# Sorted experts: the order of stores, ranks and slots, and four PSUM banks for three normalisations

## The chip, the cores and the metric

One NeuronCore of a Trainium2 chip runs the whole program as one launch. The metric is the device time of an execution in microseconds (us), the median of several executions. Five engines work side by side: TensorE (PE, its weight loads shown as PEld), VectorE (DVE), ScalarE (ACT), GpSimd (POOL) and SyncE (SP). SP issues most of the DMAs, POOL issues the indirect ones (gathers and scatters by an index), and each of the two handles its own instructions strictly in order: an instruction that waits holds up all that stand behind it.

## The reference, cut to what matters

The program is a block of six layers on 1024 tokens of 512 features (16 x 64 tokens). Each layer is normalised and added to the residual `x`; the last one is a mixture of eight experts of which each token uses two, with a shared expert for all tokens.

```python
def _L1_ffn_ref(x, gate_w, gate_b, W1, W2, W3, Ws1, Ws2, Ws3):
    logits = xt @ gate_w.T
    scores = jax.nn.softmax(logits.astype(jnp.float32), axis=-1)
    biased = scores + gate_b
    _, idx = jax.lax.top_k(biased, TOPK)                  # TOPK = 2 of E = 8
    weights = jnp.take_along_axis(scores, idx, axis=1).astype(x.dtype)
    dw = jnp.zeros((T, E), x.dtype).at[jnp.arange(T)[:, None], idx].add(weights)
    h = jax.nn.silu(jnp.einsum('td,eid->tei', xt, W1)) * jnp.einsum('td,eid->tei', xt, W3)
    y = jnp.einsum('tei,edi,te->td', h, W2, dw)
    z = jax.nn.silu(xt @ Ws1.T) * (xt @ Ws3.T) @ Ws2.T
    return (y + z).reshape(B, S, D)
...
x = x + _L0_xattn_ref(_layernorm(x, axis=-1), ctx_2048, ctx_2048, ...)   # phase a
x = x + _L0_attn_ref(_layernorm(x, axis=-1), ...)                        # phase b
x = x + _L0_ffn_ref(_layernorm(x, axis=-1), ...)                         # phase c
x = x + _L1_xattn_ref(_layernorm(x, axis=-1), ctx_2048, ...)             # phase c
x = x + _L1_attn_ref(_layernorm(x, axis=-1), ...)                        # phase e
x = x + _L1_ffn_ref(_layernorm(x, axis=-1), ...)                         # phase f
```

## The kernel before, in words

The layers are phases a, b, c, e and f, one after the other with a barrier of all engines between them. The tokens are held as NP = 8 tiles of P = 128 rows. There is no scheduler: each phase writes out the instructions of each engine by hand, in order, and semaphores (`wait_ge`, `then_inc`) hold the engines together. Products that need full precision split both operands into a high part (rounded by ACT) and a low part (the rest, by DVE), and TensorE makes three matmuls of 512 columns from them (`product`, line 1992).

**The normalisation.** `Norm` opens the phases b, c, e and f. DVE scales each of the eight tiles to `xn` (line 105), TensorE transposes it in four pieces into a PSUM bank (line 142), and ACT and DVE copy the bank to `xnT` (lines 130 and 122); in phase f ACT writes the high part of every tile, and DVE the low part `xnL` (line 118). Two banks are used in turn, so the transposes of tile p wait until tile p-2 has been copied. Phase c transposes nothing. In b and e `xn` has two slots, in f all eight.

**Phase f, up to the tiles.** After the normalisation come the logits of the gate (24 matmuls) and their transposes. DVE chooses two experts for each token (`gate`), which ends with the matrix `mk` (line 1800). TensorE counts ranks from `mk` (`rank`, lines 2009 to 2016) and DVE makes of them `slots`, the row of each token and choice in a list sorted by expert, and `wix`, the expert of each tile of that list (`place`, lines 1808 to 1823). TensorE works on the shared expert meanwhile: `shared_up` for four units, `shared_down` for two halves. POOL waits for `slots` and issues 16 scatters of `xn` to `x_slots` in memory (line 1759); among them, and behind them, stand the gathers of expert weights (line 1754).

**Phase f, the tiles.** The sorted list has NT = 23 tiles of 128 rows. For each tile t, POOL gathers the weights of its expert (128 rows of 3072 floats, 1.57 MB) into one of three slots of `exp.raw`, SP loads the tile's tokens (256 KB) into one of three slots of `xg` (line 1719), TensorE transposes them (line 2059), ACT and DVE split tokens and weights into high and low parts (lines 1926, 1848, 723 and 731), TensorE makes 12 matmuls up and 6 down, ACT unloads the result to one of three slots of `yb` (line 1949), and SP stores it (line 1723). The engines run this as a pipeline: in round t TensorE is at the up products of tile t, the transposes of tile t+2 and the down products of tile t-1; ACT and DVE split the weights of tile t+2 (up) and of tile t+1 (down). The gather of a tile waits until DVE has split the last third of the weights of the tile three before it, which had its slot. SP's part is this:

```python
sp.wait_ge(s_scat, 16 * 2 * NP)
for t in range(3):
    load_tile(t)
for t in range(NT):
    if t + 3 < NT:
        load_tile(t + 3)    # waits: tile t's tokens have been transposed
    store_tile(t)           # waits: ACT has unloaded tile t's result
```

Behind the last store POOL gathers the results back per token (line 1771), DVE adds them to the residual with their weights (line 1902), and SP writes the output.

Of the kernel before, what the change touches and what calls it, by code (L numbers as in the profile page):

```python
# [4 lines left out]
F32 = mybir.dt.float32  # L5
# [3 lines left out]
ALU = mybir.AluOpType  # L9
# [3 lines left out]
P = 128  # L13
B, T, D = 16, 64, 512
# [56 lines left out]

class Norm:

    def __init__(self, ph, g, ring, transposed=True, split=False, keep=False):
        self.g, self.ring = g, ring
        self.keep = keep or not transposed
        self.xn = ph.sb("xn", [P, NP if self.keep else 2, D])

        self.xnT = ph.sb("xnT", [P, KC, NP * P], F32R if split else F32) if transposed else None
        self.xnL = ph.sb("xnL", [P, KC, NP * P], F32R) if split else None
        self.mv = ph.sb("mv", [P, NP, 2])
        self.sd, self.rstd = ph.sb("sd", [P, NP]), ph.sb("rstd", [P, NP])
        self.s_stat, self.s_sd, self.s_rstd = ph.sem("stats"), ph.sem("sd"), ph.sem("rstd")
        self.s_xn, self.s_xnt = ph.sem("xn"), ph.sem("xnT_psum")
        self.s_xnc = [ph.sem(f"xnT{i}") for i in range(2)]
        self.s_xnl = ph.sem("xnL")

    def vector(self, nc, dve):  # L90

        for p in range(NP):
            nc.vector.bn_aggr(self.mv[:, p, :], self.g.st[:, p, :]).then_inc(self.s_stat, 1)
        dve.wait_ge(self.s_stat, NP)
        nc.vector.tensor_scalar(self.sd[:], self.mv[:, :, 1], LN_EPS, None, ALU.add).then_inc(self.s_stat, 1)
        dve.wait_ge(self.s_sd, 1)
        nc.vector.reciprocal(self.rstd[:], self.sd[:]).then_inc(self.s_rstd, 1)
        dve.wait_ge(self.s_rstd, 1)
        for p in range(NP):
            slot = p  # L100
            if not self.keep:
                slot = p % 2
                if p >= 2:
                    dve.wait_ge(self.s_xnt, p - 1)
            nc.vector.tensor_scalar(self.xn[:, slot, :], self.g.X[:, p, :], self.mv[:, p, 0:1], self.rstd[:, p:p + 1],
                                    ALU.subtract, ALU.mult).then_inc(self.s_xn, 1)
            if self.xnT is not None and p >= 1:
                self.vector_copy(nc, dve, p - 1)
        if self.xnT is not None:
            self.vector_copy(nc, dve, NP - 1)  # L110

    def vector_copy(self, nc, dve, p):

        cols = slice(p * P, (p + 1) * P)
        bank = self.ring[p % 2][:].rearrange("p (k n) -> p k n", k=KC)
        if self.xnL is not None:
            dve.wait_ge(self.s_xnc[p % 2], p // 2 + 1)
            nc.vector.tensor_tensor(self.xnL[:, :, cols], bank, self.xnT[:, :, cols].bitcast(F32), ALU.subtract)\
                .then_inc(self.s_xnl, 1)
        elif p % 2 == 1:  # L120
            dve.wait_ge(self.s_xnt, p + 1)
            nc.vector.tensor_copy(self.xnT[:, :, cols], bank).then_inc(self.s_xnc[1], 1)

    def scalar(self, nc, act):
        act.wait_ge(self.s_stat, NP + 1)
        nc.scalar.activation(self.sd[:], self.sd[:], ACT.Sqrt).then_inc(self.s_sd, 1)
        if self.xnT is not None:
            for p in range(0, NP, 2 if self.xnL is None else 1):
                act.wait_ge(self.s_xnt, p + 1)
                nc.scalar.activation(self.xnT[:, :, p * P:(p + 1) * P],  # L130
                                     self.ring[p % 2][:].rearrange("p (k n) -> p k n", k=KC), ACT.Copy)\
                    .then_inc(self.s_xnc[p % 2], 1)

    def tensor(self, nc, pe):
        for p in range(NP):
            pe.wait_ge(self.s_xn, p + 1)
            if p >= 2:
                pe.wait_ge(self.s_xnc[p % 2], p // 2)
                if self.xnL is not None:
                    pe.wait_ge(self.s_xnl, p - 1)  # L140
            for k in range(KC):
                last = nc.tensor.transpose(self.ring[p % 2][:, k * P:(k + 1) * P],  # L142
                                           self.xn[:, p if self.keep else p % 2, k * P:(k + 1) * P], self.g.ident[:])
# [538 lines left out]
class Experts:  # L682

    def __init__(self, nc, xs):
        self.ph = ph = Phase(nc, "exp")
        sb, sem = ph.sb, ph.sem
        self.NE, self.IC, self.RS = NE, 2, 3
        self.EW = EW = 2 * KC * 256 + self.IC * D
        self.raw = sb("raw", [P, self.RS, EW])
# [13 lines left out]
        sp.dma_start(self.gb[:], w["gate_b"].to_broadcast([P, self.NE])).then_inc(self.s_gw, 16)  # L703

    def load_shared(self, sp, w):
        sp.dma_start(self.raw[:, 0, :], w["shared"]).then_inc(self.s_shared, 16)

    def gate_high(self, nc, act):
        act.wait_ge(self.s_gw, 32)
# [6 lines left out]
    def high(self, nc, act, n, c):  # L716
        if c == 0:
            if n == 0:
                act.wait_ge(self.s_shared, 16)
            else:  # L720
                act.wait_ge(self.s_raw[n % self.RS], 16 * len(range(n, 0, -self.RS)))
        cols = slice(c * 1024, c * 1024 + 1024)
        nc.scalar.activation(self.wh[:, n % 2, cols], self.raw[:, n % self.RS, cols], ACT.Copy)            .then_inc(self.s_uh if c < 2 else self.s_dh, 1)  # L723

    def low(self, nc, dve, n, c):
        if c < 2:
            dve.wait_ge(self.s_uh, 2 * n + c + 1)
        else:
            dve.wait_ge(self.s_dh, n + 1)
        cols = slice(c * 1024, c * 1024 + 1024)  # L730
        nc.vector.tensor_tensor(self.wl[:, n % 2, cols], self.raw[:, n % self.RS, cols],  # L731
                                self.wh[:, n % 2, cols].bitcast(F32), ALU.subtract)            .then_inc(self.s_ul if c < 2 else self.s_dl, 1)


def phase_b(nc, g, w, tern):
# [13 lines left out]
    sc = [ps(f"sc{i}", [P, 512]) for i in range(2)]  # L749
    ring = [ps(f"ring{i}", [P, 512]) for i in range(2)]  # L750
    av = [ps(f"av{i}", [P, 512]) for i in range(2)]
    norm = Norm(ph, g, ring)
    tern.scratch(ph)


# [572 lines left out]
def phase_e(nc, g, w, exp):  # L1328
# [20 lines left out]
    pq, pk = ps("q", [P, 512]), ps("kv", [P, 512])  # L1349
    ring = [ps(f"ring{i}", [P, 512]) for i in range(2)]  # L1350
    pS = ps("Sp", [P, 4, 512])
    norm = Norm(ph, g, ring)
    s_w, s_wo, s_rope, s_m0, s_m = sem("wqkv"), sem("wo"), sem("rope"), sem("mask_zero"), sem("mask")
    s_d, s_z = sem("dve_chain"), sem("vb_zero")
    s_pj, s_pq, s_pkv, s_v, s_qr, s_qt, s_qc = (sem(n) for n in ("proj_psum", "q_read", "kv_read", "v", "rotated", "qkT_psum", "qkT"))
# [300 lines left out]
def phase_f(nc, g, w, exp, out, stored):  # L1656
# [21 lines left out]
    sa = sb("sa", [P, 2, 512])  # L1678
    hp = sb("hp", [P, 2, 512])
    hh, hl = sb("hh", [P, 2, IC, 512], F32R), sb("hl", [P, 2, IC, 512], F32R)  # L1680
    xg = sb("xg", [P, 3, D])
    xh, xl = sb("xh", [P, 2, KC, P], F32R), sb("xl", [P, 2, KC, P], F32R)
    yb = sb("yb", [P, 3, D])
    pa = [ps(f"a{i}", [P, 512]) for i in range(2)]
    pb = [ps(f"b{i}", [P, 512]) for i in range(2)]
    py = [ps(f"y{i}", [P, 512]) for i in range(4)]
    norm = Norm(ph, g, pa, split=True, keep=True)
    yg = [t[:].rearrange("p k n -> p (k n)").bitcast(F32).rearrange("p (a n) -> p a n", n=D)
          for t in (norm.xnT, norm.xnL)]
    ys = nc.dram_tensor("y_slots", [NT * P, D], F32, kind="Internal").ap()  # L1690
# [22 lines left out]
    with nc.Block() as block:  # L1713
        @block.sync
        def _(sp):
# [9 lines left out]
            sp.wait_ge(s_scat, 16 * 2 * NP)  # L1725
            for t in range(3):
                load_tile(t)
            for t in range(NT):
                if t + 3 < NT:
                    load_tile(t + 3)  # L1730
                store_tile(t)
            o = out.rearrange("(a b) t n -> (b t) a n", b=2)
            for lo, n in ((0, 4), (4, 2), (6, 1), (7, 1)):
                sp.wait_ge(s_c, 2 * (lo + n))
# [4 lines left out]
        def _(pool):  # L1739
# [10 lines left out]
            def gather_weights(t):  # L1750
                n = t + 1
                if n >= RS:
                    pool.wait_ge(s_dl, n - RS + 1)
                pool.indirect_dma_start(exp.raw[:, n % RS, :], None, w["experts"],
                                        bass.IndirectOffsetOnAxis(ap=wix[:, t:t + 1], axis=0)).then_inc(s_raw[n % RS], 16)

            pool.wait_ge(s_slot, 1)
# [17 lines left out]
        def _(dve):  # L1775
# [94 lines left out]
            for h in range(2):  # L1870
                V.tensor_copy(lgT[:, 512 * h:512 * h + 512], py[h][0:NE, :]).then_inc(s_ltc, 1)
            gate()
            shared_product(0)
            place()
            for u in range(1, NU):
                shared_product(u)
            add_shared(0)
            add_shared(1)
# [107 lines left out]
        def _(pe):  # L1986
# [115 lines left out]
            norm.tensor(nc, pe)  # L2102
            logits()
            shared_up(0)
            shared_up(1)
            rank()
            shared_up(2)
            shared_down(0)
            shared_up(3)
# [99 lines left out]
```

## Time and profile before

| what | value |
|---|---|
| time, median of 3 executions | 1222.93 us (1219.56 to 1223.91) |
| time of the profiled execution | 1230.79 us |
| its span, first to last instruction | 1229.0 us |
| granted TensorE clock over the span | 0.905 |
| busy share of the span: PE, DVE, ACT, POOL | 81%, 50%, 36%, 10% |

The profiled execution took 1.79 us more than its span, and 7.9 us more than the median. Phase f begins at 940 us of the span, its first tile is transposed at 1013 us, the last one's tokens at 1180 us, and the last store is issued at 1196 us. The busy shares are means over phases with different limits, so they say little about phase f; there the views of a stretch and the chain of waits are to be read.

### The profile page before, as it was taken

How to read it: one execution, taken by the hardware profiler on the slowest of the kernel's cores; microseconds unless marked ns; L12 is line 12 of the kernel's file. 1: busy time of each engine (PE TensorE's matmuls, PEld its weight loads, DVE VectorE, ACT ScalarE, POOL GpSimd, SP SyncE). 2: the span in 40 equal slices, each digit the busy share in tenths (PEclk: the TensorE clock that was granted, in tenths of full speed). 3: DMA queues.
4: the chain of work that ended last, by engine and by line, in shares of the span. 5: the costliest groups of instructions: out<-in, count | busy, mean ns of one | idle time of the engine just before them, and what ended most of it. 6: DMA issues, size and time to landing. Idle time of an engine off the chain costs nothing. (4 is left out here: it accounts for less than half of the span.)

```text
span 1229.0 us, 13747 instructions
## 1 busy us (share of the span) xinstructions
PE 990.9 (81%) x5070; PEld 569.8 (46%) x5070; DVE 620.5 (50%) x1292; ACT 443.8 (36%) x720; POOL 120.5 (10%) x145
## 2 busy tenths in 40 slices
PE   1799999999489999999967763799976956777770
PEld 0333333333157766666623331565553645655550
DVE  4122222222423553553358896598994436666643
ACT  1100000001245554443358772233432215565540
POOL 2300000000200000000010036100000050111105
PEclk9899999999779999999979887779997887888895
DMA  7989999992150130000060000300000085777736
GB/s 288 417 340 410 393 390 391 389 370 108 51 224 1 69 138 1 1 1 1 1 259 1 1 1 0 139 1 1 1 1 1 11 311 186 271 273 265 271 123 205
DMA packets 30402, 193.66 MB, mean 158 GB/s; under 512 B 5007, under 2 KB 5007, under 8 KB 20480
## 3 DMA queue, kind: packets, MB, share of 16 engines
q1 hardware_dynamic: 23328, 148.03, 30.8%
q0 software_dynamic: 5872, 44.57, 10.1%
q8 instruction: 41, 0.67, 0.2%
q10 hardware_dynamic: 1136, 0.18, 0.1%
q14 instruction: 25, 0.20, 0.0%
HBM read 174.28 MB, written 18.36 MB: 157 GB/s over the span
## 5 line engine op out<-in xcount | busy, mean ns | idle before, releaser
L612 PE MATMUL a_en<-a_ctT,a_xnT 128*64 128x512 f32 x384 | 92.5, 625 | 8.4 <-ACT a_xnT L548 8.4
L655 PE MATMUL a_out<-a_ctx,a_a 128*64 128x512 f32 (+1 forms) x416 | 91.0, 594 | 0.0
L731 DVE TENSOR_TENSOR exp_wl<-exp_raw,exp_wh 128x1024 fp32r<-128x1024 f32 x72 | 85.8, 1222 | 9.5 <-ACT exp_wh L723 9.2
L817 DVE TENSOR_REDUCE b_nmax<-b_sc 128x1 f32<-128x512 f32 x64 | 44.2, 691 | 69.4 <-PE b_sc L926 69.4
L723 ACT ACTIVATE exp_wh<-exp_raw 128x1024 fp32r<-128x1024 f32 x72 | 73.0, 1052 | 2.3 <-DMA exp_raw<-in_experts,f_wix 2.3
L944 PEld LDWEIGHTS b_av<-b_vT,b_wT 128*128 128x128 f32 x512 | 62.7, 193 | 22.6 <-ACT b_wT L870 18.7
L944 PE MATMUL b_av<-b_vT,b_wT 128*128 128x64 f32 x512 | 71.2, 283 | 0.0
L863 ACT ACTIVATE b_wts<-b_sc,b_nmax 128x512 f32<-128x512 f32 x64 | 44.0, 688 | 62.9 <-DVE b_nmax L817 62.9
L2059 PE MATMUL f_a<-ident,f_xg 128*128 128x128 f32 x92 | 18.1, 329 | 50.9 <-DMA f_xg<-x_slots 50.8
L558 ACT ACTIVATE a_E<-a_en,a_nmax 128x1601 f32<-128x1601 f32 x8 | 12.8, 1597 | 126.9 <-DVE a_nmax L465 121.9
L642 PE MATMUL a_wsb<-a_ctx,a_wz 128*32 128x512 f32 (+1 forms) x416 | 57.9, 596 | 0.8 <-ACT a_wrow_out L565 0.8
L655 PEld LDWEIGHTS a_out<-a_ctx,a_a 128*64 128x64 f32 (+1 forms) x416 | 29.2, 137 | 61.5 <-issue 61.5
L492 DVE SCALAR_TENSOR_TENSOR a_xt<-a_xt,a_vec,a_out 128x512 f32<-128x512 f32 x8 | 6.0, 747 | 94.2 <-PE a_out L655 94.2
L612 PEld LDWEIGHTS a_en<-a_ctT,a_xnT 128*64 128x64 f32 x384 | 26.7, 143 | 56.3 <-issue 53.9
L565 ACT ACTIVATE a_wrow_out<-a_wsb 128x512 f32<-128x512 f32 x16 | 9.6, 597 | 111.2 <-PE a_wsb L642 111.2
L481 DVE TENSOR_SCALAR a_colr<-a_ring 128x6 f32<-128x6 f32 (+1 forms) x40 | 6.4, 160 | 84.8 <-PE a_ring L628 84.8
L1848 DVE TENSOR_TENSOR f_xl<-f_a,f_xh 128x512 fp32r<-128x512 f32 x23 | 15.9, 691 | 54.7 <-ACT f_xh L1926 54.7
L1992 PE MATMUL f_b<-exp_wh,f_xh 128*128 128x512 f32 x92 | 42.6, 463 | 0.0
L628 PEld LDWEIGHTS a_ring<-a_cws,a_E 128*128 128x128 f32 (+1 forms) x208 | 26.1, 194 | 35.5 <-issue 30.3
L628 PE MATMUL a_ring<-a_cws,a_E 128*128 128x130 f32 (+1 forms) x208 | 32.8, 299 | 11.7 <-DVE a_cws L470 8.0
L1263 PE MATMUL c_h<-tern_w,c_xqT 128*128 128x512 bf16 x128 | 34.8, 434 | 8.0 <-ACT c_xqT L1179 8.0
L935 PE MATMUL b_ring<-ident,b_wts 128*128 128x128 f32 x256 | 39.5, 277 | 0.9 <-ACT b_wts L863 0.9
(358 smaller groups left out, 2065.2 us busy)
## 6 DMA issues: line engine op xcount, KB each, us to landing
a_ctT<-in_ctxT SPq DMA_DIRECT2D x24, 2048.0 KB, 16.5
a_ctx<-in_ctx SPq DMA_DIRECT2D x16, 3072.0 KB
b_tern_raw<-in_f SPq DMA_DIRECT2D x4, 2048.0 KB, 7.7
x_slots<-c_zero SPq DMA_DIRECT2D x23, 256.0 KB, 5.6
f_xg<-x_slots SPq DMA_DIRECT2D x23, 256.0 KB, 3.7
y_slots<-f_yb SPq DMA_DIRECT2D x23, 256.0 KB, 2.6
a_ctL<-in_ctxL SPq DMA_DIRECT2D x8, 260.0 KB, 17.7
a_ctx<-in_ctx SPq DMA_DIRECT2D x16, 130.0 KB
```

Of the source, the lines that this page charges most:

```text
L612: last = nc.tensor.matmul(en[h * T:(h + 1) * T, 512 * c:512 * c + chunk_cols(c)], xnT[:, k, b * T:(b + 1) * T], moving(p, h, c, k), start= ...
L628: last = nc.tensor.matmul(bank[0:rows, 130 * j:130 * j + 130], E[:, i * P:i * P + rows], cws[:], start=True, stop=True)
L642: last = nc.tensor.matmul(wsb[32 * q:32 * q + 32, :], wz[0:rows, i, :], ctx[0:rows, b % CS, i, :], start=(i < 4), stop=(i + 4 >= MT))
L655: last = nc.tensor.matmul(out[h * T:(h + 1) * T, :], a2[0:rows, i, h * T:(h + 1) * T], ctx[0:rows, (2 * p + h) % CS, i, :], start=(i == 0) ...
L723: nc.scalar.activation(self.wh[:, n % 2, cols], self.raw[:, n % self.RS, cols], ACT.Copy) .then_inc(self.s_uh if c < 2 else self.s_dh, 1)
L731: nc.vector.tensor_tensor(self.wl[:, n % 2, cols], self.raw[:, n % self.RS, cols], self.wh[:, n % 2, cols].bitcast(F32), ALU.subtract) .th ...
L817: nc.vector.tensor_reduce(nmax[:, u % 4:u % 4 + 1], sc[u % 2][:], AX.X, ALU.max, negate=True)\
L863: nc.scalar.activation(wts[:, u % 2, :], sc[u % 2][:], ACT.Exp, bias=nmax[:, u % 4:u % 4 + 1], accum_out=rsum[:, u % 4:u % 4 + 1]).then_in ...
L935: last = nc.tensor.transpose(ring[u % 2][:, f * P:(f + 1) * P], wts[:, u % 2, f * P:(f + 1) * P], g.ident[:])
L944: last = nc.tensor.matmul(av[u % 2][:, 0:T], wT[:, u % 3, f, :], vT[:, p % 2, f, h * T:(h + 1) * T], start=(f == 0), stop=(f == KC - 1))
L1263: last = nc.tensor.matmul(pre[q][:], xqT[:, p % 2, k, :], w1[:, k, q * 512:(q + 1) * 512], start=(k == 0), stop=(k == KC - 1))
L1992: last = nc.tensor.matmul(out, a, b, start=(start and n == 1), stop=(stop and n == 3 * len(parts)))
```

## The change

It has four parts. In SP's queue a store stands behind three more loads than before: the store of tile t-3 follows the load of tile t+3. On TensorE `rank` moves from behind `shared_up(1)` to behind `shared_up(0)`, and on DVE `place` moves ahead of `shared_product(0)`. The normalisations of phases b, e and f go round four PSUM banks instead of two, with banks that the phase uses later anyway; DVE's copies follow its scalings at a distance of three tiles, and `xn` has four slots in b and e. The weight slots become three tensors, of which the last two are allocated in phase f alone.

```diff
-        self.keep = keep or not transposed
-        self.xn = ph.sb("xn", [P, NP if self.keep else 2, D])
+        self.R = len(ring) if transposed else NP
+        self.slots = NP if keep or not transposed else self.R
+        self.xn = ph.sb("xn", [P, self.slots, D])
...
+        lag = self.R - 1
         for p in range(NP):
-            slot = p
-            if not self.keep:
-                slot = p % 2
-                if p >= 2:
-                    dve.wait_ge(self.s_xnt, p - 1)
...
-            if self.xnT is not None and p >= 1:
-                self.vector_copy(nc, dve, p - 1)
+            if p >= self.slots:
+                dve.wait_ge(self.s_xnt, p - self.slots + 1)
+            nc.vector.tensor_scalar(self.xn[:, p % self.slots, :], self.g.X[:, p, :], self.mv[:, p, 0:1],
+                                    self.rstd[:, p:p + 1], ALU.subtract, ALU.mult).then_inc(self.s_xn, 1)
+            if self.xnT is not None and p >= lag:
+                self.vector_copy(nc, dve, p - lag)
...
     def tensor(self, nc, pe):
+        R = self.R
         for p in range(NP):
             pe.wait_ge(self.s_xn, p + 1)
-            if p >= 2:
-                pe.wait_ge(self.s_xnc[p % 2], p // 2)
+            if p >= R:
+                pe.wait_ge(self.s_xnc[p % 2], (p - R) // 2 + 1)
                 if self.xnL is not None:
-                    pe.wait_ge(self.s_xnl, p - 1)
+                    pe.wait_ge(self.s_xnl, p - R + 1)
...
-    norm = Norm(ph, g, ring)                          # phase b
+    norm = Norm(ph, g, ring + av)
...
-    norm = Norm(ph, g, ring)                          # phase e
+    norm = Norm(ph, g, ring + [pq, pk])
...
-    norm = Norm(ph, g, pa, split=True, keep=True)     # phase f
+    norm = Norm(ph, g, pa + pb, split=True, keep=True)
...
-            for t in range(NT):
+            for t in range(NT + 3):
                 if t + 3 < NT:
                     load_tile(t + 3)
-                store_tile(t)
+                if t >= 3:
+                    store_tile(t - 3)
...
             gate()
-            shared_product(0)
             place()
-            for u in range(1, NU):
+            for u in range(NU):
                 shared_product(u)
...
             shared_up(0)
+            rank()
             shared_up(1)
-            rank()
             shared_up(2)
```

## Rows read from the trace of the kernel before

**Rows 1.** Windows: us and length, busy us (pieces) of each engine, granted clock, DMA share, GB/s.

```profile
1003.00:1017.00 14.00, 1.51 (x6) 0.71 (x4) 4.79 (x5) 0.60 (x1) 1.89 (x2) 0.61 0.97 381
1092.00:1123.00 31.00, 23.47 (x93) 18.18 (x94) 19.30 (x23) 18.27 (x27) 3.10 (x4) 0.83 0.76 268
```

**Rows 2.** Chain that ended last, in the tiles: start us, us, what.

```profile
1038.03 0.67 PE f_a L2059 x4
...
1057.06 0.32 SPq L1723
1057.42 3.45 DMA f_xg<-x_slots
...
1117.41 2.57 PE f_y L1992 x6
...
1179.61 0.74 PE f_a L2059 x4
...
1187.81 1.40 PE f_b L1992 x6
```

**Rows 3.** Waits of SP's queue in phase f: us in total, times, longest.

```profile
SPq L1723 <- ACT f_yb L1949: 150.8, 23, 18.0
```

**Rows 4.** Timeline, ACT and POOL at the weights: start us, us, what.

```profile
1046.88 1.99 ACT L723 ACTIVATE exp_wh<-exp_raw 128x1024 fp32r<-128x1024 f32 x2
...
1051.83 0.94 POOL L1754 DMA_INDIRECT exp_raw<-in_experts,f_wix  x1 [6.72 <-DVE exp_wl L731]
```

**Rows 5.** DMA from 1031 to 1180 us: queue, MB, share; issues, median us to landing.

```profile
q0 software_dynamic: 2724, 29.74, 54.8%
q1 hardware_dynamic: 5472, 9.96, 21.1%
...
exp_raw<-in_experts,f_wix POOLq DMA_INDIRECT x18, 7.4
```

**Rows 6.** DMA issues from 1003 to 1017 us.

```profile
exp_raw<-in_experts,f_wix POOLq DMA_INDIRECT x2, 10.5
```

**Rows 7.** Timeline of phase f around ranks and slots.

```profile
969.09 0.23 DVE L1800 TENSOR_TENSOR f_mk<-f_oh 128x64 bf16<-128x64 f32 x1
...
971.53 0.39 PE L1992 MATMUL f_a<-f_xnT,exp_wh 128*128 128x512 f32 x1
...
977.16 0.20 PE L2009 MATMUL f_y<-f_mk,f_tri 128*128 128x65 bf16 x1
...
979.97 1.31 POOL L1759 DMA_INDIRECT x_slots<-f_xn,f_slots  x1 [38.75 <-DVE f_slots L1816]
...
1029.12 0.93 POOL L1754 DMA_INDIRECT exp_raw<-in_experts,f_wix  x1 [20.39 <-DVE exp_wl L731]
```

**Rows 8.** Chain that ended last, from the scatters to the first tiles.

```profile
1000.63 2.87 DMA x_slots<-f_xn,f_slots
...
1003.90 13.25 DMA f_xg<-x_slots
...
1039.22 0.94 ACT exp_wh L723
```

**Rows 9.** Chain in the normalisation of phase f, and the logits behind it.

```profile
942.55 1.13 PE f_a L142 x4
...
950.30 0.69 DVE f_xnL L118
950.99 0.46 DVE f_xn L105
...
955.28 7.04 PE f_y L1992 x24
```

**Rows 10.** Timeline, the normalisation of phase b and the product behind it.

```profile
334.68 2.98 PE L142 MATMUL b_ring<-ident,b_xn 128*128 128x128 f32 x12 [14.03 <-DVE b_xn L105]
...
343.75 0.69 DVE L122 COPY b_xnT<-b_ring 128x512 f32<-128x512 f32 x1 [1.21 <-PE b_ring L142]
...
344.54 3.67 PE L895 MATMUL b_proj<-b_wq,b_xnT 128*128 128x512 f32 x8 [0.83 <-issue]
```

More of the change, by code:

```diff
@@ L98, in vector, with bank @@
         dve.wait_ge(self.s_rstd, 1)
+        lag = self.R - 1
         for p in range(NP):
-            slot = p
-            if not self.keep:
-                slot = p % 2
-                if p >= 2:
-                    dve.wait_ge(self.s_xnt, p - 1)
-            nc.vector.tensor_scalar(self.xn[:, slot, :], self.g.X[:, p, :], self.mv[:, p, 0:1], self.rstd[:, p:p + 1],
-                                    ALU.subtract, ALU.mult).then_inc(self.s_xn, 1)
-            if self.xnT is not None and p >= 1:
-                self.vector_copy(nc, dve, p - 1)
+            if p >= self.slots:
[4 more added lines that the diff above has]
+                self.vector_copy(nc, dve, p - lag)
         if self.xnT is not None:
-            self.vector_copy(nc, dve, NP - 1)
+            for p in range(NP - lag, NP):
+                self.vector_copy(nc, dve, p)
+    def bank(self, p):
+        return self.ring[p % self.R][:].rearrange("p (k n) -> p k n", k=KC)
     def vector_copy(self, nc, dve, p):
         cols = slice(p * P, (p + 1) * P)
-        bank = self.ring[p % 2][:].rearrange("p (k n) -> p k n", k=KC)
         if self.xnL is not None:
             dve.wait_ge(self.s_xnc[p % 2], p // 2 + 1)
-            nc.vector.tensor_tensor(self.xnL[:, :, cols], bank, self.xnT[:, :, cols].bitcast(F32), ALU.subtract)\
+            nc.vector.tensor_tensor(self.xnL[:, :, cols], self.bank(p), self.xnT[:, :, cols].bitcast(F32), ALU.subtract)\
                 .then_inc(self.s_xnl, 1)
@@ L121, in vector_copy @@
             dve.wait_ge(self.s_xnt, p + 1)
-            nc.vector.tensor_copy(self.xnT[:, :, cols], bank).then_inc(self.s_xnc[1], 1)
+            nc.vector.tensor_copy(self.xnT[:, :, cols], self.bank(p)).then_inc(self.s_xnc[1], 1)
     def scalar(self, nc, act):
@@ L129, in scalar @@
                 act.wait_ge(self.s_xnt, p + 1)
-                nc.scalar.activation(self.xnT[:, :, p * P:(p + 1) * P],
-                                     self.ring[p % 2][:].rearrange("p (k n) -> p k n", k=KC), ACT.Copy)\
-                    .then_inc(self.s_xnc[p % 2], 1)
+                nc.scalar.activation(self.xnT[:, :, p * P:(p + 1) * P], self.bank(p), ACT.Copy).then_inc(self.s_xnc[p % 2], 1)
     def tensor(self, nc, pe):
+        R = self.R
         for p in range(NP):
             pe.wait_ge(self.s_xn, p + 1)
-            if p >= 2:
-                pe.wait_ge(self.s_xnc[p % 2], p // 2)
+            if p >= R:
+                pe.wait_ge(self.s_xnc[p % 2], (p - R) // 2 + 1)
                 if self.xnL is not None:
-                    pe.wait_ge(self.s_xnl, p - 1)
+                    pe.wait_ge(self.s_xnl, p - R + 1)
             for k in range(KC):
-                last = nc.tensor.transpose(self.ring[p % 2][:, k * P:(k + 1) * P],
-                                           self.xn[:, p if self.keep else p % 2, k * P:(k + 1) * P], self.g.ident[:])
+                last = nc.tensor.transpose(self.ring[p % R][:, k * P:(k + 1) * P],
+                                           self.xn[:, p % self.slots, k * P:(k + 1) * P], self.g.ident[:])
             last.then_inc(self.s_xnt, 1)
@@ L688, in __init__ @@
         self.EW = EW = 2 * KC * 256 + self.IC * D
-        self.raw = sb("raw", [P, self.RS, EW])
+        self.raw = [sb("raw0", [P, EW])]
         self.wh, self.wl = sb("wh", [P, 2, EW], F32R), sb("wl", [P, 2, EW], F32R)
@@ L705, in load_shared @@
     def load_shared(self, sp, w):
-        sp.dma_start(self.raw[:, 0, :], w["shared"]).then_inc(self.s_shared, 16)
+        sp.dma_start(self.raw[0][:], w["shared"]).then_inc(self.s_shared, 16)
     def gate_high(self, nc, act):
@@ L722, in high @@
         cols = slice(c * 1024, c * 1024 + 1024)
-        nc.scalar.activation(self.wh[:, n % 2, cols], self.raw[:, n % self.RS, cols], ACT.Copy)            .then_inc(self.s_uh if c < 2 else self.s_dh, 1)
+        nc.scalar.activation(self.wh[:, n % 2, cols], self.raw[n % self.RS][:, cols], ACT.Copy)            .then_inc(self.s_uh if c < 2 else self.s_dh, 1)
     def low(self, nc, dve, n, c):
@@ L730, in low @@
         cols = slice(c * 1024, c * 1024 + 1024)
-        nc.vector.tensor_tensor(self.wl[:, n % 2, cols], self.raw[:, n % self.RS, cols],
+        nc.vector.tensor_tensor(self.wl[:, n % 2, cols], self.raw[n % self.RS][:, cols],
                                 self.wh[:, n % 2, cols].bitcast(F32), ALU.subtract)            .then_inc(self.s_ul if c < 2 else self.s_dl, 1)
@@ L1680, in phase_f @@
     hh, hl = sb("hh", [P, 2, IC, 512], F32R), sb("hl", [P, 2, IC, 512], F32R)
+    exp.raw += [sb(f"raw{i}", [P, exp.EW]) for i in range(1, RS)]
     xg = sb("xg", [P, 3, D])
@@ L1753, in gather_weights @@
                     pool.wait_ge(s_dl, n - RS + 1)
-                pool.indirect_dma_start(exp.raw[:, n % RS, :], None, w["experts"],
+                pool.indirect_dma_start(exp.raw[n % RS][:], None, w["experts"],
                                         bass.IndirectOffsetOnAxis(ap=wix[:, t:t + 1], axis=0)).then_inc(s_raw[n % RS], 16)
```

## The prediction, made before the changed kernel ran

> **What bounds the kernel now.** I read the chain of waits first, because phase f mixes stages with different limits. In the tiles it has one picture that comes back in each round: ACT unloads a result, SP issues the store (0.32 us), SP issues the next load, 3.45 us pass until the tokens land, TensorE transposes them [rows 2]. So the load of tile t+4 stands in SP's queue behind the store of tile t, and the store waits for ACT. The view of SP's own waits says the same: 150.8 us in 23 waits for ACT's unloading [rows 3]. From the transposes of tile 4 at 1038.03 to those of tile 22 at 1179.61 there are 18 rounds, 7.87 us each [rows 2].
>
> The view by stretches shows that no engine needs that long. 31 us in the middle are 3.94 rounds; per round PE is busy 5.96 us, DVE 4.90, ACT 4.64, at a granted clock of 0.83, with the DMA engines 76% busy [rows 1]. At full clock PE needs less: six matmuls take 1.40 us in the drain, against 2.57 us in a stretch at the half clock [rows 2]. So the round is a ring of latencies, not an occupied engine.
>
> Ahead of the tiles the chain runs through the normalisation, logits, shared products until the ranks, POOL's 16 scatters, the loads of the first tokens [rows 7 to 9].
>
> **The stores behind the loads.** Nothing is added or taken; 23 stores and 23 loads only change places. The load of tile t+3 then waits for the transposes of tile t alone, which are done about three rounds before its tokens are needed; 3.45 us of landing and 0.32 us of issue [rows 2] disappear in that. The reverse danger is a late store, since ACT may not refill a `yb` slot before the store three tiles back has landed. The store of tile t-3 stands behind a load that waits for the transposes of tile t, which PE makes in round t-2; ACT refills the slot in round t+1. More than a round of cover remains, and if it were gone the cost would be a store's landing, no more than the 3.45 us of the load, per round: the gain would just be given back.
>
> What is late next? The weights. The gather of tile k+4 is released by DVE's last split of round k, and ACT needs its data in round k+2. The median gather takes 7.4 us from issue to landing [rows 5]. From ACT's first split of a round to POOL's next issue pass 1051.83 - 1046.88 = 4.95 us [rows 4]. These make a ring over two rounds: two rounds cannot take less than 7.4 + 4.95 = 12.35 us, one not less than 6.2 us. The other floors: the DMA queues move 39.7 MB in 149 us, or 2.09 MB in each of 19 rounds; at the 381 GB/s of the stretch with a DMA share of 0.97 [rows 1, 5] that is 5.5 us, and by the shares (75.9% of 149 us over 19) 5.95 us [rows 5]. PE needs at most the 5.96 us of now [rows 1]. All four lie close below 6.2, so I take 6.3 us for a round, 0.1 us for hitches. 18 x (7.87 - 6.3) = **28.2 us**. Bounds: 5.95 us a round gives 34.5 us. The upper bound comes from the two gathers between 1003 and 1017 us, which took 10.5 us because they ran into each other [rows 6]: (10.5 + 4.95) / 2 = 7.7 us, which gives 3 us. I lean to the median, since the gathers of the tiles are a round apart and already share the DMA engines with one load and one store each.
>
> The Trainium skill, "DMA: Bandwidth & Descriptors", section "Queues, rings and completion order", has a rule that speaks against this: each DMA engine goes round-robin over the queue rows with work, a packet at a time, so a load that comes early takes turns from a gather in flight. By that rule alone the gather would tend to its long row and the 28.2 us to the low end of 3; the 10.5 us beside the first loads [rows 6] agree with it, and the 7.4 us already hold one load's and one store's turns [rows 5].
>
> **The start of the tiles.** Tile 4's tokens came at 1038.03 and ACT began on its weights at 1039.22, though the gather issued at 1029.12 had landed by 1029.12 + 7.4 = 1036.5 [rows 2, 5, 7, 8]. The tokens no longer come late there: **2.7 us** more, between 0 and 2.7.
>
> **Rank and slots ahead.** `mk` is ready at 969.3, and `rank` begins at 977.16, behind the second unit, which begins at 971.53 [rows 7]. It can begin at 971.53: **5.6 us** earlier, and with it `slots`, the 16 scatters, the loads behind them. TensorE's matmuls are as many as before. What `place` now delays is `shared_product(0)`: first scatter minus rank is 2.8 us [rows 7], with the five instructions behind the slots I estimate at most 5 us in all. Cover: PE has the second unit (5.6 us) and half of the third before it needs that product's bank, some 8 us. If the cover failed, PE would stall by 1 to 2 us and end the shared products so much later; but between 1003 and 1017 us it is busy 1.51 us of 14, waiting for the first tokens [rows 1], so even that is covered. Does the start stay on the scatters? The last one lands at 1003.5, and the tokens that the chain waits for land 13.25 us after that, at 1017.15 [rows 8], beside gathers of 10.5 us [rows 6]; the first of these stand behind the scatters in POOL's queue and move with them. Low end 3 us, if the loads then meet the gathers worse; high end 8, if the third gather, which waits for DVE and not for POOL, comes after the loads.
>
> **Four banks.** In phase f two tiles cost 2.98 us now (one pass of the chain: transposes, copy, low part, next scaling), the transposes themselves 1.13 us a tile [rows 9]. With four banks the first limits are PE at about 1 us a tile (12 transposes in 2.98 us, [rows 10]) and DVE at 0.46 + 0.69 = 1.15 us a tile [rows 9]. Eight tiles of DVE are 9.2 us from about 942.0 (one scaling before the first transposes at 942.55), and the last copy comes about 1 us late, since it waits for PE and ACT: the logits begin near 952.4 instead of 955.28 [rows 9], **2.8 us** earlier (2 to 3). In phase b the transposes run 334.68 to about 344.5 with the copy; back to back they would end at 334.68 + 8 x 0.99 = 342.6, against a last copy that starts at 343.75 now [rows 10]: **1.1 us**, and the same again in phase e, which has the same code and lengths (0.5 to 1.2 each). The banks borrowed are first used after the wait on all copies that stands there already, so nothing is queued behind them. The split of the weight slots moves addresses only: no gather into the second or third slot is issued before phase f now either.
>
> The drain behind the last tile, the gathers of results and the output stay.
>
> **Sum.** 28.2 + 2.7 + 5.6 + 2.8 + 1.1 + 1.1 = 41.5 us. The profiled execution took 1230.79 us, 1.79 around a span of 1229.0, so it would take 1189.3. It was 7.9 us above the median of the three runs, 1222.93; I take the gain as the same there: **1181 us**, 3.4% faster. Its own range, by the bounds of each term (35 + 2.7 + 8 + 3 + 2.4 = 51, and with a round of 6.7 us 21 + 2 + 3 + 2 + 1 = 29): 1172 to 1194.
>
> **Rivals.**
> - *The gathers stretch* because early loads and stores share the DMA engines with them: a landing of 9.25 us, between 7.4 and 10.5 [rows 5, 6], makes rounds of (9.25 + 4.95) / 2 = 7.1 us; 18 x 0.77 = 14 us in the tiles, 27 in all, 1196 us. For it: a DMA share of 0.76 that must rise to about 0.95. Against: the floor of 5.5 to 5.95 us leaves room. The Trainium skill's rule of the round-robin, in the section named above, would lead here.
> - *The load was hidden anyway*: the gather, not SP, sets the round, because two of them in flight take 10.5 us each, rounds stay near 7.7; 3 us in the tiles and 10 elsewhere, 1210 us. Against: ACT takes up the weights some 2.7 us after landing already at tile 4.
> - *The clock goes the other way*: the granted clock was 0.83 in the tiles [rows 1], 1.0 being 2.4 GHz, so 1.2 GHz was granted for a third of the time. If the tiles ran at 1.2 GHz throughout, 18 matmuls would be 3 x 2.57 = 7.7 us, the transposes 1.1 and the rest 0.5, 9.3 us a round: 26 us lost, 13 kept elsewhere, 1236 us, slower. It decides where PE needs over 7.87 + 13 / 18 = 8.6 us a round. Against: PE idles less than before in each round, and the half clock has followed idle PE here, as from 1003 to 1017 us, with PE busy 1.51 us of 14 and a clock of 0.61 [rows 1].
> - *The stores choke*: ACT waits for `yb` and the rounds stay at 7.87; 13 us from the rest, 1210 us. Against: the count of rounds above.
>
> **Chances.** The forecast 0.78; gathers stretch 0.12; load hidden anyway or stores choke 0.06 together; the clock 0.02; no effect at all 0.02. A range of 1170 to 1200 takes in the first two and the bounds of their costs, and leaves out the others. Faster by over 0.5% (the three runs differ by 0.36%, so less cannot be told from nothing here): 0.95; within 0.5%: 0.02; slower: 0.03.
>
> **What would show it.** In the chain of the changed kernel the pieces from SP and the token load vanish from the rounds, and gathers of weights with ACT's first split take their place; ACT shows waits for the weights, PE none for the tokens. 18 rounds take 113 us. The first scatter stands 8.4 us nearer to the start of phase f than now, near 979.97 - 8.4 - 2.2 = 969.4, and from the first transposes of phase f to the logits pass 9.9 us in place of 12.7. The prediction is wrong if the gathers' median landing rises above 8.5 us, if ACT waits for stores before line 1949, or if PE's busy time fills the rounds at a low clock.

## The result, and the profile after

The changed kernel takes 1189.55 us (median of 4 executions, 1185.12 to 1192.63) against 1223.42 us for the kernel before (4 executions, 1219.56 to 1228.21): a ratio of 0.9719, 95% interval 0.9671 to 0.9766. In a second comparison, on one chip with three of the experiments, it took 1183.75 us against 1229.27, ratio 0.9651, interval 0.9607 to 0.9695. By the ratios it is faster by 34 and 43 us; 41.5 us had been forecast, a time of 1181 us and a range of 1170 to 1200, which holds both medians. The profiled execution took 1190.82 us, 1189.1 of them the span, 39.9 us less than the span before.

First the chain of waits of the changed kernel, in phase f (start us, us, what). It answers to [rows 2, 8, 9].

```profile
939.48 1.13 PE f_a L141 x4
...
945.57 2.40 DVE f_xnL L118 x4
947.97 0.24 issue
948.21 7.20 PE f_y L1992 x24
...
967.51 1.31 POOL x_slots L1760
...
988.17 3.02 DMA x_slots<-f_xn,f_slots
...
991.58 10.43 DMA f_xg<-x_slots
...
1018.15 8.74 DMA exp_raw<-in_experts,f_wix
...
1026.97 1.06 ACT exp_wh L722
1028.06 2.36 DVE exp_wl L730 x2
1030.44 1.24 DVE exp_wl L730
1031.68 0.26 issue
1031.94 9.72 DMA f_raw<-in_experts,f_wix
...
1041.74 1.06 ACT exp_wh L722
...
1140.21 1.07 ACT exp_wh L722
```

In the tiles SP and the token load are gone. What comes back is the ring that the prediction had put next: ACT's first split of a weight slot, DVE's three low parts, POOL's gather into the slot, ACT again with the tile two rounds later. From 1026.97 to 1031.94 pass 4.97 us, against the 4.95 read before; the gather of this pass takes 9.72.

The waits of the stretch 1027 to 1140 us (engine, line, what it waited for: us, times, longest) say the same.

```profile
ACT exp_wh L722 <- DMA f_raw<-in_experts,f_wix: 21.8, 11, 2.9
PE f_y L1992 <- DVE f_hl L1866: 21.3, 14, 3.0
ACT exp_wh L722 <- DMA exp_raw<-in_experts,f_wix: 6.6, 4, 2.2
```

ACT waits for weights in 15 of 17 rounds, 28.4 us together. TensorE's wait for DVE has the same source as far as DVE's order goes: the low part `f_hl` stands behind the splits there. In the same list no engine waits for tokens. SP still waits for ACT's unloading, 109.8 us against 150.8 [rows 3], but nothing urgent stands behind it.

The transfers of the same stretch (queue: packets, MB, share; issues, KB, median us to landing), beside [rows 5]:

```profile
q0 software_dynamic: 2448, 26.74, 67.9%
q1 hardware_dynamic: 4495, 8.17, 20.6%
...
f_raw<-in_experts,f_wix POOLq DMA_INDIRECT x11, 8.3
exp_raw<-in_experts,f_wix POOLq DMA_INDIRECT x5, 7.4
```

Over all 18 gathers of the tiles the median landing is 8.3 us, where it was 7.4. By the ring that makes (8.3 + 4.97) / 2 = 6.64 us a round. Measured from ACT's split of tile 4's weights, at 1020.89, to that of tile 22, at 1140.21, 18 rounds take 6.63 us each; the same 18 took 7.87 before (1039.22 to 1180.88).

Last the stretches: the unbroken transposes of phase b, and the tiles; the third line is of the kernel before, nearly all of its tiles (us and length, busy us of PE, PEld, DVE, ACT, POOL, granted clock, DMA share, GB/s).

```profile
337.00:344.00 7.00, 5.78 (x33) 5.25 (x34) 6.11 (x12) 2.40 (x4) 0.00 (x0) 0.75 0.97 396
...
1027.00:1140.00 113.00, 91.72 (x413) 71.50 (x412) 83.10 (x102) 77.91 (x119) 14.98 (x16) 0.96 0.89 310
...
1046.90:1180.00 133.10, 99.98 (x406) 76.33 (x405) 84.90 (x102) 78.57 (x119) 14.99 (x16) 0.87 0.76 267
```

In the tiles the granted clock is 0.96 instead of 0.87 (the 0.83 of [rows 1] is one stretch of 31 us), and the DMA share 0.89 instead of 0.76. PE is busy 81% of the stretch. No engine is full: the round is a ring of latencies still, only a shorter one.

**The ledger.** Between the same points of the two traces:

| piece | forecast, us | measured, us | from |
|---|---|---|---|
| first transposes of b to the first product | 1.1 | 3.7 | 9.86 to 6.20 |
| the same in phase e | 1.1 | 2.6 | 9.86 to 7.22 |
| the same in phase f, to the logits | 2.8 | 4.0 | 12.73 to 8.73 |
| logits to the first scatter | 5.6 | 5.4 | 24.69 to 19.30 |
| first scatter to the split of tile 4's weights | 2.7 | 5.9 | 59.25 to 53.38 |
| 18 rounds | 28.2 | 22.3 | 141.66 to 119.32 |
| behind tile 22's split, to the end | 0 | -0.8 | 48.1 to 48.9 |
| between these pieces | 0 | -0.5 | the rest |
| from b's first transposes to the end | 41.5 | 42.6 | 894.3 to 851.7 |

Ahead of phase b the two traces differ by 2.7 us the other way (b's first transposes at 334.68 and 337.39). In the profiles of all kernels run here they begin between 328.9 and 337.7 us, though phase a is the same code in each; so this is the scatter of phase a, and the comparison is better made behind it.

### The profile page after: what moved, and what is told of

Read it like the earlier page. It is cut to its first block and busy times, and to the rows that moved or that the text cites. A ratio compares the mean times of both kernels' runs of the same rounds, so it can differ in the third digit from the quotient of the medians.

```text
span 1189.1 us, 13727 instructions
## 1 busy us (share of the span) xinstructions
PE 971.3 (82%) x5055; PEld 561.7 (47%) x5070; DVE 618.0 (52%) x1292; ACT 442.0 (37%) x720; POOL 121.2 (10%) x145
## 5 line engine op out<-in xcount | busy, mean ns | idle before, releaser
L730 DVE TENSOR_TENSOR exp_wl<-f_raw,exp_wh 128x1024 fp32r<-128x1024 f32 x48 | 57.3, 1223 | 29.2 <-ACT exp_wh L722 29.0
L722 ACT ACTIVATE exp_wh<-f_raw 128x1024 fp32r<-128x1024 f32 x48 | 48.8, 1051 | 26.1 <-DMA f_raw<-in_experts,f_wix 26.1
L1992 PE MATMUL f_y<-exp_wh,f_hh 128*128 128x512 f32 x62 | 27.7, 447 | 32.3 <-DVE f_hl L1866 29.4
L869 ACT ACTIVATE b_wT<-b_ring 128x512 f32<-128x512 f32 x64 | 38.2, 597 | 2.4 <-PE b_ring L934 2.4
```

The source lines that it names most:

```text
L722: nc.scalar.activation(self.wh[:, n % 2, cols], self.raw[n % self.RS][:, cols], ACT.Copy) .then_inc(self.s_uh if c < 2 else self.s_dh, 1)
L730: nc.vector.tensor_tensor(self.wl[:, n % 2, cols], self.raw[n % self.RS][:, cols], self.wh[:, n % 2, cols].bitcast(F32), ALU.subtract) .th ...
L869: nc.scalar.activation(wT[:, v % 3].rearrange("p k n -> p (k n)"), ring[v % 2][:], ACT.Copy)\
L1992: last = nc.tensor.matmul(out, a, b, start=(start and n == 1), stop=(stop and n == 3 * len(parts)))
```

## The experiments

**The parts alone.** Three kernels, each the kernel before with one part: the order of the stores, the place of `rank` and `place`, the four banks (with the weight slots as three tensors).

stores_only:

```diff
-            for t in range(NT):
+            for t in range(NT + 3):
                 if t + 3 < NT:
                     load_tile(t + 3)
-                store_tile(t)
+                if t >= 3:
+                    store_tile(t - 3)
```

> The kernel before with one part of the change, the stores three tiles behind the loads. My theory: this part alone changes the rounds of the tiles, from 7.87 us to the 6.66 us of the changed kernel, and the start of the tiles by a few us: 24 to 27 us less in all, a ratio of 0.978 to 0.981. Rival, that the loads were hidden by the gathers before and the whole gain comes from the other two parts together: a ratio over 0.99 and rounds above 7.5 us.

Measured: 1203.26 us (6 executions) against 1223.41, ratio 0.983, interval 0.9797 to 0.9864, 20.2 us less, where 24 to 27 had been expected. 18 rounds take 6.73 us each, which by itself is 18 x (7.87 - 6.73) = 20.5 us. The transfers of its tiles (1030 to 1150 us, columns as above):

```profile
f_xg<-x_slots SPq DMA_DIRECT2D x16, 256.0 KB, 5.4
exp_raw<-in_experts,f_wix POOLq DMA_INDIRECT x18, 8.3
```

Here the weight slots are still one tensor, and the gathers land in 8.3 us too. So the rise from 7.4 comes with the order of the stores and not with the split of the slots. By the ring (8.3 + 4.95) / 2 = 6.63.

rank_only:

```diff
             gate()
-            shared_product(0)
             place()
-            for u in range(1, NU):
+            for u in range(NU):
                 shared_product(u)
...
             shared_up(0)
+            rank()
             shared_up(1)
-            rank()
```

> The kernel before with rank behind the first unit and place ahead of the first shared product, nothing else. My theory: the first scatter comes 5.5 us earlier behind the logits, and the whole chain of the tiles moves with it, perhaps 2.7 us more since the first token loads meet fewer gathers: 5 to 8 us less, a ratio of 0.9935 to 0.996; the rounds stay at 7.87 us. Rival: the tokens are not what the start waits for, and the ratio is 0.999 to 1.001.

Measured: 1214.68 us (6 executions), ratio 0.9914, interval 0.9883 to 0.9945, 8.7 us less. The logits begin at 958.15 and the first scatter, here from the timeline of POOL (start us, us, what, idle before), at 977.34:

```profile
977.34 1.31 POOL L1759 DMA_INDIRECT x_slots<-f_xn,f_slots  x1 [33.26 <-DVE f_slots L1816]
```

That is 19.19 us instead of 24.69 [rows 7, 9]: 5.5 us by this part alone. The rest of the 8.7 us, which is more than the 5 to 8 expected (the interval reaches down to 6.7), is mostly the start of the tiles: from the first scatter to the split of tile 4's weights pass 55.7 us instead of 59.25. The first tokens land in 10.22 us, where it is 13.25 before, 13.39 in stores_only and 13.27 in norms_only. The rounds stay at 7.80 us.

norms_only, the calls alone, with the phases noted behind them (the class `Norm` is that of the changed kernel):

```diff
-    norm = Norm(ph, g, ring)                          # phase b
+    norm = Norm(ph, g, ring + av)
...
-    norm = Norm(ph, g, ring)                          # phase e
+    norm = Norm(ph, g, ring + [pq, pk])
...
-    norm = Norm(ph, g, pa, split=True, keep=True)     # phase f
+    norm = Norm(ph, g, pa + pb, split=True, keep=True)
```

> The kernel before with four banks in the three normalisations (and the weight slots as three tensors), nothing else. My forecast gave 5.0 us for it; from the trace of the changed kernel I read 3.7 + 2.6 + 4.0 = 10.3 us between the first transposes and the first product behind them in phases b, e and f. If those reach the end: a ratio near 0.9915. Rival, that the phases behind b and e give part of it back: 0.994 to 0.997.

Measured: 1216.51 us (12 executions), ratio 0.9942, interval 0.9918 to 0.9967, 6.9 us less, where 5.0 had been forecast for the three normalisations. The ratio lies in the range of this expectation's rival, and 0.9915 just outside the interval. The gathers land in 7.1 us with the slots as three tensors, and the rounds are 7.68 us. The gains of the three parts add: 1 - 0.017 - 0.0086 - 0.0058 = 0.9686, between the two measurements of the whole.

**A fourth weight slot.** If the ring of the gather sets 6.63 us, one slot more lets it run over three rounds. Then it asks for no more than (8.3 + 4.97) / 3 = 4.4 us a round, and something else must set the round. The fourth slot lies in the memory of phase f's `xn`, which is free when the scatters have been read from it.

```diff
-        self.NE, self.IC, self.RS = NE, 2, 3
+        self.NE, self.IC, self.RS = NE, 2, 4
...
-    exp.raw += [sb(f"raw{i}", [P, exp.EW]) for i in range(1, RS)]
+    exp.raw += [sb(f"raw{i}", [P, exp.EW]) for i in range(1, RS - 1)]
...
+    exp.raw.append(norm.xn[:].rearrange("p k n -> p (k n)")[:, 0:exp.EW])
...
                 if n >= RS:
                     pool.wait_ge(s_dl, n - RS + 1)
+                if n == RS - 1:
+                    pool.wait_ge(s_scat, 16 * 2 * NP)
```

> The changed kernel with a fourth slot for gathered weights (it lies in the normalisation's own tile, free once the scatters have landed). My theory: the round of the changed kernel, 6.66 us, is half of a ring of a gather's landing (8.3 us) and 4.95 us until its slot is free again; with four slots this ring runs over three rounds and is no limit, and the round falls to the next floor, the DMA engines, which are busy 89% of 6.66 us, so near 6.0 us: 17 x 0.65 = 11 us less than the changed kernel, a ratio to the kernel before of 0.960 to 0.966. Rival, that the DMA engines are full already and stretch the gathers as the slots allow: rounds stay at 6.6 us, the gathers take 10 us or more, and the ratio is 0.970 to 0.974.

Measured: 1161.04 us (5 executions, 1160.2 to 1165.02), ratio 0.9489, interval 0.9459 to 0.9518. It beats both kernels, by more than had been expected. 18 rounds take 5.37 us each. The chain in the tiles (start us, us, what) is now made of engines:

```profile
1041.16 0.42 DVE f_hl L1869
1041.59 0.04 issue
1041.63 1.67 PE f_y L1995 x6
1043.30 1.40 PE f_b L1995 x6
1044.70 0.22 PE f_y L2088 x2
1044.92 1.40 PE f_b L1995 x6
```

The stretch of the tiles, with the columns of the stretches above:

```profile
1013.00:1100.00 87.00, 81.32 (x391) 64.41 (x390) 79.94 (x98) 74.38 (x113) 14.98 (x16) 1.00 1.00 378
```

PE is busy 93% of it, DVE 92%, and the DMA share reads 1.00. The gathers take longer than ever, and in the list of waits of this stretch no engine waits for them or for tokens (the gathers' line in the stretch, us to landing):

```profile
DMA to landing us min/median/max: 8.5/9.5/10.2
```

So a landing of 9.5 us costs nothing once it stands outside the ring. The same bytes are moved in 5.37 us a round, so the ring, and not the DMA engines, set 6.63 us.

**The changed kernel again**, beside the next three.

> The changed kernel once more, for a closer ratio. My theory: the three parts add up, 0.983, 0.9914 and 0.9942 against the kernel before, so 1 - 0.0314 = 0.969. Rival, that they take from each other: 0.973 or more.

Measured: the ratio 0.9651 given above, its interval holding the 0.969 and leaving out the rival's 0.973; 18 rounds of 6.75 us, landing 8.4.

**Thin traffic.** Are the gathers slower because early loads and stores take turns from them? In this kernel the token loads from the fourth tile on, and all stores, move 16 of 128 rows; the waits and the order are those of the changed kernel. It leaves out most of the routed result.

```diff
-                sp.dma_start(xg[:, t % 3, :], exp.xs[t * P:(t + 1) * P, :]).then_inc(s_xg[t % 3], 16)
+                m = P if t < 3 else 16
+                sp.dma_start(xg[0:m, t % 3, :], exp.xs[t * P:t * P + m, :]).then_inc(s_xg[t % 3], 16)
...
-                sp.dma_start(ys[t * P:(t + 1) * P, :], yb[:, t % 3, :]).then_inc(s_ys[t % 3], 16)
+                sp.dma_start(ys[t * P:t * P + 16, :], yb[0:16, t % 3, :]).then_inc(s_ys[t % 3], 16)
```

> The changed kernel with token loads from tile 3 on and all result stores cut to 16 of their 128 rows (so most of the routed result is left out; phase c zeroes the second table too). My theory: a gather's landing grew from 7.4 to 8.3 us because a load and a store now share the DMA engines with most of every gather; without them the landing is 6.9 to 7.2 us and the round (7.05 + 4.95) / 2 = 6.0 us. Rival, that the gathers grew because they follow each other more closely: the landing stays at 8 us and the round at 6.6 us.

Measured, one execution: 1179.75 us. The transfers of its tiles (1027 to 1124 us):

```profile
q1 hardware_dynamic: 956, 0.98, 3.3%
...
f_raw<-in_experts,f_wix POOLq DMA_INDIRECT x11, 7.2
exp_raw<-in_experts,f_wix POOLq DMA_INDIRECT x5, 7.2
```

With q1 down from 20.6% to 3.3% the gathers land in 7.2 us again, and 18 rounds take 6.10 us each; the ring with this landing gives (7.2 + 4.97) / 2 = 6.1. The time is hard to compare, since phase a scatters by as much: from b's first transposes to the end it is 840.3 us, against 851.3 in changed_again. The rise and the loss of the rounds both go away with the traffic, so the loads and stores in their new order are the cause, and the rival, that gathers closer together stretch each other, falls for three slots: they follow each other more closely here than in the changed kernel. The Trainium skill's rule of turns between queue rows ("DMA: Bandwidth & Descriptors", section "Queues, rings and completion order") names a way in which it can come about: each DMA engine goes round the queue rows that have work, a packet at a time. The trace agrees in the direction, 1.1 us of landing, but does not show the turns.

**The fourth slot with the stores in their old place.**

```diff
-            for t in range(NT + 3):
+            for t in range(NT):
                 if t + 3 < NT:
                     load_tile(t + 3)
-                if t >= 3:
-                    store_tile(t - 3)
+                store_tile(t)
```

> The changed kernel with the fourth weight slot, but with the stores back in their place of before, one load apart. My theory: the ring over SP's queue (unloading, store issue, load, transposes) sets the round again, 7.6 to 7.9 us, whatever the weights do, and only ranks and normalisations remain: a ratio of 0.984 to 0.987. Rival, that the extra slot gives its gain by itself: a ratio under 0.975.

Measured: 1207.11 us (4 executions), ratio 0.9835, interval 0.9778 to 0.9891; 18 rounds of 7.71 us. Its waits in the tiles (1010 to 1140 us):

```profile
PEld f_a L2061 <- DMA f_xg<-x_slots: 40.4, 16, 4.0
ACT f_xh L1928 <- PE f_a L2061: 39.4, 16, 4.3
```

The old ring is back: tokens late in 16 rounds, while in the whole list no engine waits for weights. The fourth slot is worth 5.37 against 6.63 us a round behind the stores' new place, and nothing (7.71 against the 7.68 of norms_only) with the old one.

**The fourth slot with thin traffic**, the edits of both: does the full DMA share set 5.37 us?

> The kernel with four weight slots, with the token loads from tile 3 on and the stores cut to 16 of 128 rows (most of the routed result left out). With four slots the round was 5.37 us, with PE busy 94% and VectorE 92% of it and a DMA share of 1.00 at 380 GB/s. My theory: the engines set that round, and thinner transfers change nothing, 5.3 to 5.4 us. Rival, that the DMA engines set it: 1.64 MB a round at 380 GB/s would take 4.3 us, and the round falls to VectorE's 5.0 us.

Measured, one execution: 1160.91 us, 18 rounds of 5.37 us, as with full traffic. The same stretch:

```profile
1013.00:1100.00 87.00, 81.40 (x392) 64.46 (x391) 79.73 (x98) 74.35 (x114) 15.01 (x17) 1.00 0.82 300
```

The DMA share falls from 1.00 to 0.82 and PE's and DVE's busy times stay. So the compute engines set that round, although the transfers looked full. Which of PE and DVE does was not separated. The gathers still take 8.9 us here, against 7.2 with three slots and the same thin traffic. At a time 1.7 of them are in flight (8.9 / 5.37), against 1.2 there (7.2 / 6.10), so the gathers slow each other as well.

## Why the prediction was right, and where its terms were off

**The ring of SP was what it was said to be.** The stores behind the loads took SP and the token load out of the chain, alone (stores_only) and with the rest. The fourth slot with the old order puts the old ring back. The rival "load hidden anyway" asked for rounds near 7.7 us, "stores choke" for 7.87; both fall with 6.63. ACT waits 0.3 us at line 1949 from 1027 to 1140 us, and for TensorE, not for stores.

**What was next in line was right, its landing was not.** The weights' gather took over with (landing + 4.95) / 2, as written down. The term that was off is its input: 7.4 us of landing and 6.3 us a round; the trace shows 8.3 (just under the 8.5 that the prediction set as a sign of being wrong) and 6.63, so 18 rounds gave 22.3 us in place of 28.2. The landing had been measured with a load and a store per round, and I took it that "the 7.4 us already hold one load's and one store's turns". They held next to nothing of it: with the traffic nearly gone a gather lands in 7.2 us, and beside all of it, in the old order, in 7.1 (norms_only, four_slots_old_order) to 7.4. Only in the new order, at its shorter rounds, do the loads and stores cost the gathers something. The rival "gathers stretch" was right about the mechanism (thin_traffic: 7.2 us) and put the landing at 9.25 us, too high; the truth lies between it and the forecast, at about half the way (0.9 of 1.85 us). It was not separated how much of the rise comes from the order and how much from the shorter round, which brings the same bytes in less time.

**The floors.** By the shares the DMA engines were to allow no less than 5.95 us a round; with four slots 5.37 was reached. That floor was false. The one by bytes, 5.5 us at 381 GB/s, was undercut by 0.1 us: 2.0 to 2.1 MB a round went at 378 GB/s, and even there PE and DVE set the round. The prediction counts four floors close below 6.2; it gives three, and 5.5 is not close.

**The start of the tiles** gave 5.9 us, not 2.7. The tokens of the first tiles landed in 10.43 us instead of 13.25 [rows 8], 2.8 us. The prediction had this as the high end of its term for rank and slots, 8 us in place of 5.6, "if the third gather, which waits for DVE and not for POOL, comes after the loads". That is what the traces show: POOL issues the third of the gathers behind the scatters, the one that waits for DVE, 3.9 us behind the loads of 1003.90 [rows 8] before and 9.3 us behind those of 991.58 now.

```profile
1007.80 0.93 POOL L1754 DMA_INDIRECT exp_raw<-in_experts,f_wix  x1 [3.67 <-DVE exp_wl L731]
...
1000.88 0.94 POOL L1755 DMA_INDIRECT f_raw<-in_experts,f_wix  x1 [8.87 <-DVE exp_wl L730]
```

In rank_only it is 9.2 us with a landing of 10.22 us, in stores_only 3.8 and 13.39, in norms_only 3.6 and 13.27; so the 2.8 us belong to the earlier rank. The rest, about 3 us, is near the 2.7 that the prediction took for tile 4.

**Rank and slots** gave 5.4 of 5.6 us up to the first scatter, and rank_only shows 5.5 with nothing else changed; with the 2.8 us of the tokens the term is 8.2, at its high end.

**The normalisations** gave 10.3 us, not 5.0, between these two traces, and for a different reason in each phase. The prediction kept the transposes at the speed of [rows 10] throughout, twelve in 2.98 us. Here is TensorE's timeline in phase b of the changed kernel (start us, us, what, count, idle before), and behind it that of stores_only, which has the two banks of before:

```profile
337.39 1.97 PE L141 MATMUL b_ring<-ident,b_xn 128*128 128x128 f32 x8 [14.03 <-DVE b_xn L102]
339.15 1.70 PE L141 MATMUL b_av<-ident,b_xn 128*128 128x128 f32 x8
340.68 1.04 PE L141 MATMUL b_ring<-ident,b_xn 128*128 128x128 f32 x8
341.56 1.21 PE L141 MATMUL b_av<-ident,b_xn 128*128 128x128 f32 x8
343.59 3.67 PE L894 MATMUL b_proj<-b_wq,b_xnT 128*128 128x512 f32 x8 [0.83 <-ACT b_xnT L130]
...
328.88 2.98 PE L142 MATMUL b_ring<-ident,b_xn 128*128 128x128 f32 x12 [14.02 <-DVE b_xn L105]
332.09 1.18 PE L142 MATMUL b_ring<-ident,b_xn 128*128 128x128 f32 x8 [0.23 <-DVE b_xn L105]
334.00 1.11 PE L142 MATMUL b_ring<-ident,b_xn 128*128 128x128 f32 x8 [0.73 <-DVE b_xn L105]
335.90 0.66 PE L142 MATMUL b_ring<-ident,b_xn 128*128 128x128 f32 x4 [0.78 <-DVE b_xn L105]
337.38 3.67 PE L895 MATMUL b_proj<-b_wq,b_xnT 128*128 128x512 f32 x8 [0.83 <-issue]
```

In the changed kernel the first eight take 1.97 us, the third eight 1.04: the granted clock rose while the transposes ran on, 0.75 on average over the stretch. In the trace before it stayed at the half clock, and the last four still took 1.12 us. But in phase b the new banks were not needed for the rise: stores_only keeps the two banks and their gaps, and its transposes are fast from the thirteenth on. From the first transposes to the first product pass 8.50 us there and 8.54 in rank_only, against 9.86 before. So 1.3 of the 3.7 us belong to the one trace before, and not to the change; the seven traces with four banks show 6.20 to 7.35.

In phase e the three traces with two banks show 9.86 us, at the half clock throughout, and the seven with four banks 7.18 to 7.23, where the last eight transposes take about 1.2 us. There closing the gaps gave their length and a faster clock behind it. In phase f the chain runs through DVE, as the prediction said, and DVE takes 9.1 us from its first scaling to its last low part, against 9.2 forecast. The last copy, which was to come about 1 us late, did not: the logits begin 0.24 us behind the last low part. That is most of the 1.2 us between 2.8 and 4.0.

In the times of norms_only the part is worth 6.9 us, interval 4.0 to 10.0 (0.33% to 0.82% of 1223.41), which holds both the forecast 5.0 and the 9.0 that are left of the 10.3; whether some of that is given back later was not separated.

**The clock** rose in the tiles, to 0.96, as the rival against it was argued down: PE idles less. It can have added little to the rounds: between 1027 and 1140 us TensorE stands in the chain of the changed kernel only once, for 2.36 us at 1059.97. With the fourth slot PE is busy 5.0 us a round at a granted clock of 1.00, so there a lower clock would be felt; no run shows that round at one.

**The sum.** The terms were off both ways: 6 us too much in the rounds, 8 too little in the pieces ahead of them, and 1.3 lost in pieces that were put at nothing. Their sum, 41.5, came within 1.1 us of the trace, which is luck and no proof of them. The first comparison, 34 us (29 to 40), lies below it, just too low to hold it; the second, 43 us (38 to 48), holds it.

## What to carry to other kernels

When a wait is taken out of a round, write down the next ring with its formula, and its latency as one that will rise: a landing that was measured at 76% DMA share is not the landing at 89%. A latency in a ring can be shortened, or spread over one more buffer: here the shorter landing of thin_traffic gave rounds of 6.10 us, the fourth slot 5.37. A look for memory that is already dead (here the normalised tokens) paid some 20 to 28 us (the ratios 0.9651 and 0.9719 against 0.9489). A buffer can be worth nothing without the right order in a queue (7.71 against 7.68 us a round), so what is found useless alone has to be tried again behind the change that makes it the bound.

## What was unexpected of the hardware

- A DMA share says little of what is spare. With four slots it read 1.00 at 378 GB/s; with an eighth of the load and store bytes 0.82 at 300 GB/s; the rounds were 5.37 us in both. Nor does a byte cost a fixed share. The gathers' queue, q0, took 2.75 us of all engines' time per MB before (54.8% of 149 us for 29.74 MB [rows 5]), 2.87 in the changed kernel (67.9% of 113 us for 26.74 MB) and 2.58 with four slots (72.7% of 87 us for 24.47 MB), where the engines were busiest. So a floor that is worked out from a share moves with the traffic.
- Transposes in f32 alone, behind 14.03 us of an idle TensorE, raised the granted clock in phase b: eight of them went from 1.97 to 1.04 us in the changed kernel. In stores_only, with gaps of 0.23 to 0.78 us, the granted clock was 0.50 over the 3.1 us of the first twelve and 0.99 over the 4.5 us behind them; in the trace before it was 0.50 over all 9.0 us. Why the same code stayed low there is open. The Trainium skill ("TensorE: Matmul & The Clock Gate", section "Part 4: PE-mode transpose"), with times for bf16, says that the full clock does not engage for transposes; for these in f32 the trace shows that it did.
- The end of phase a scatters by 9 us between profiles (328.9 to 337.7) with the same code. Two of the three parts of this change, at 8.7 and 6.9 us, are worth less than that, so single profiles were compared from phase b on.
